# Where four small steps stand in a two-layer graph attention kernel: Q bias, ELU minimum, tanh of h and output bias

## The chip, the cores and the metric

The kernel runs on one core of one Trainium2 chip. The metric is the device time of one execution in microseconds. Times come from one profiled execution, whose span (first to last instruction) is 2480.4 us, and from the timed runs beside it. Engines are called PE (TensorE, the matrix engine), DVE (VectorE), ACT (ScalarE), POOL (GpSimd) and SP (which issues the DMAs).

## The reference, cut to what matters

128 graphs of 64 nodes with 768 features pass through two layers. Layer 0 is attention with 6 heads, masked by the adjacency matrix; layer 1 is graph attention with 12 heads, whose logits are a sum of a source term and a target term, behind a tanh.

```python
# layer 0
h = jnp.maximum(_layernorm(x, axis=-1), 0.0)
q, k, v = _heads(h @ Wq + bq), _heads(h @ Wk + bk), _heads(h @ Wv + bv)
scores = jnp.einsum('bhqd,bhkd->bhqk', q, k) / np.sqrt(HEAD_SIZE)
probs = jax.nn.softmax(scores + bias, axis=-1)
x = x + (ctx @ Wf + bf)                         # ctx = probs @ v
# layer 1
f = jnp.maximum(_layernorm(x, axis=-1), 0.0)
h = jnp.einsum('bnd,ade->bane', f, W)
th = jnp.tanh(h)
attn = jnp.einsum('bane,aeo->bano', th, w_src) + swapaxes(jnp.einsum('bane,aeo->bano', th, w_dst), 2, 3)
attn = softmax(jnp.where(~adj, -999.0, leaky_relu(attn, 0.2)))
out = jax.nn.elu(attn @ h + b)
gate = jax.nn.sigmoid(f @ H_w.T + H_b)
x = x + (gate * out + (1.0 - gate) * f)
```

## The kernel before

The 8192 nodes are cut into 32 groups (GROUPS) of 256 nodes: two tiles t = 0, 1 of 128 rows, each with two graphs. Every matrix product with float32 weights is done as three float16 products (high x high, high x low, low x high), so ACT makes a rounded high part of each operand and DVE the rest, the low part.

The groups run through a software pipeline of three stages. One step i works on three groups at once: layer 0 of group i (`now`), the first half of layer 1 of group j = i - 1 (`mid`), and the last half of layer 1 of group p = i - 2 (`last`). `nxt` says that group i + 1 exists, whose layer norm is already made. Steps 0, 1, 2 and 31, 32, 33 are written out; steps 3 to 30 are one hardware loop (L542), 28 passes. `second` is step 1, `closing` step 31, `early` on POOL and ACT means steps 2 to 30.

Each engine has its own function `one(i, ...)` and executes its instructions strictly in the order in which they stand there. Engines wait for each other by semaphores; a wait stops everything behind it on that engine. There is no scheduler: the written order is the order.

In one step PE does in this order: Q projection in two halves (`project_columns(WQ, ...)`, with the last form products of the output projection of group j between its pieces), `attend(0)` of group p, K half 0, `attend(1)`, K half 1, V tile 0, `scores`, V tile 1, `project_h(0)`, `project_h(1)`, `project_gate(0)`, the two `context`, `project_gate(1)` with `logit_operands` between its pieces, `logits`, four form products (L1033). The waits of PE that the prediction speaks of:

- `attend(1)` writes PSUM pair_att[1], where Q half 1 was, and waits for `q_ready` 2i + 2, which DVE gives with `biased_columns(1, ...)` of Q (L1261, bq_col).
- `project_h(t)` waits for `v_ready` (`low_values(t)`, L1386), `project_gate(t)` for `h_ready` (`h_low(t)`, L1446).
- `logit_operands` waits for `dst_terms_ready` (POOL, L2334) and for `g_ready` 2j + 1 (`gate_argument(0)`, L1520).
- `logits` waits for `logit_rhs_ready` (`spread_over_heads`, L1543, on DVE).

On DVE, `low_part(1, t, g)` (L1257) makes the low part of the layer norm of group j from what ACT wrote (L1885). `output_first`, `output_min`, `output_last` (L1298, L1311, L1318 to L1332) are the ELU and the gated sum of group p, tile by tile: POOL adds the head bias (`add_bias`, L2294) between `output_first` and `output_min`, and ACT does the exponential (L1931) between `output_min` and `output_last`. `variance(0, rows, i + 1)` (L1217 to L1230) and `offset` (L1235) belong to the layer norm of group i + 1; POOL's `power` (L2268) stands between them. Then come the softmax of layer 0 (`scaled_scores`, `shift0`, `normal0`, L1391 to L1416), `p0_low` (L1431), and for group j `h_low`, `h_source` (L1436) and `h_target` (L1441), `split_source_and_target` (L1530 to L1536), `gate_argument(0)`, `context_low` (L1452), four `whole_sums` (L1461 to L1471), `spread_over_heads`.

On ACT, `h_parts(t)` is `h_tanh(t)` (L1988) and `h_high(t)` (L1995) of group j, and L2170 writes the high part of the layer 0 probabilities, from which SP starts the transposes of `e0` and behind them those of the next group's layer norm (L590). `h_tanh(1)` waits for `dst_prod` of tile 0. On POOL, `products(t)` multiplies the tanh with the source and target weights (L2327, L2328) and needs `dst_ready` of tile 0 before tile 1; `target_terms` is L2334; `add_output_bias(t)` (L2370) adds the output bias to x1, which `keep` and the form sums of DVE use later; `add_h` is L2299.

The lines that the change touches are in these functions:

Of the kernel before, what the change touches and what calls it, by code (L numbers as in the profile page):

```python
# [81 lines left out]
def build_two_layer_gnn(nc, x, adj, wq, bq, wk, bk, wv, bv, wf, bf, wl, b1, w_src, w_dst, wg, bg, out):  # L82
# [13 lines left out]
    with ExitStack() as ctx:  # L96
# [452 lines left out]
        def _(sp):  # L549
# [48 lines left out]
            def one(i, now, mid, last, nxt):  # L598
                j, p = i - 1, i - 2
# [125 lines left out]
                        store_form(form, 0, t_high[form])  # L725
                if seven(i):
                    late_forms()
                if second:
                    sp.wait_ge(forms_stored, TERMS_STORED)
                    for form, (kh, nh) in ((B11, (0, 0)), (B12, (0, 1)), (B21, (1, 0)), (B22, (1, 1))):  # L730
                        for part in range(2):
                            store_form(form, part, quarter_of((w_hi, w_lo)[part][:, WF], kh, nh))
                if mid:
                    first_probabilities(j, j + 1)

            steps(sp, one)
            sp.wait_ge(out_stored, 2 * DMA * GROUPS)
# [416 lines left out]
        def _(dve):  # L1154
# [213 lines left out]
            def one(i, now, mid, last, nxt):  # L1368
                j, p = i - 1, i - 2
# [349 lines left out]
                    sum_and_invert(1, p)  # L1719
                if carried:  # L1720
                    offset(1, j)
                if now:
                    dve.wait_ge(q_psum, 2 * i + 2)
                    biased_columns(1, q_pair(i, 1), qt, bq_col, col(w_undo, WQ), q_ready)
                if mid:
                    low_part(1, 0, 2 * j + 1)
                    low_part(1, 1, 2 * j + 2)
                if isinstance(i, int) and i == 1:
                    dve.wait_ge(forms_stored, FIRST_LOW_STORED)
                    low_weight(WL, 0)  # L1730
# [18 lines left out]
                    biased_columns(1, pair_prj[1], kt, bk_col, col(w_undo, WK), k_ready)  # L1749
                if isinstance(i, int) and i == 1:  # L1750
                    low_weight(WG, 1)
                second = isinstance(i, int) and i == 1
                if nxt and not second:
                    dve.wait_ge(rows_loaded, DMA * (i + 2))
                    variance(0, rows, i + 1)
                if last:
                    output_min(1, p)
                    output_last(1, p)
                if nxt and not second:
                    offset(0, i + 1)  # L1760
# [111 lines left out]
        def _(act):  # L1872
# [97 lines left out]
            def one(i, now, mid, last, nxt):  # L1970
# [181 lines left out]
                elif now:  # L2152

                    early = nxt and not second
                    if early:
                        high_values(1)
                    else:
                        act.wait_ge(s_psum, 2 * i + 2)
                        zero_gaps()
                    act.wait_ge(shifted0, i + 1)  # L2160
                    nc.scalar.activation(p0, p0, ACT.Exp).then_inc(exp0_ready, 1)
                    if early:
                        act.wait_ge(s_psum, 2 * i + 2)
                        zero_gaps()
                    else:
                        high_values(1)
                    if early:
                        h_parts(0)
                    act.wait_ge(p0_ready, i + 1)
                    nc.scalar.activation(blocks(e0[0]), p0, ACT.Copy, scale=P_TOP).then_inc(p0_hi_made, 1)  # L2170
                if closing:
# [21 lines left out]
                if second:  # L2193
                    act.wait_ge(weight_ready, made_ready(WG, 1))
                if mid:
                    if second or not nxt:
                        h_parts(0)
                    if second:
                        normalise_next()
                    h_parts(1)  # L2200
# [40 lines left out]
        def _(pool):  # L2241
# [45 lines left out]
            def one(i, now, mid, last, nxt):  # L2287
# [85 lines left out]
                if mid:  # L2373
                    if not second:
                        keep_copy()
                    products(0)
                    products(1)
                    target_terms()
                    if early:
                        add_output_bias(0)  # L2380
                        add_output_bias(1)
                    after_held(pool, gaps_held, ct_psum, 2 * i + 2)
                    nc.gpsimd.memset(gaps(past_qt), 0.0).then_inc(p1_gaps, 1)
                    if not nxt:
                        nc.gpsimd.memset(gaps_in(end_flat), 0.0).then_inc(end_cleared, 1)
# [45 lines left out]
```

## Time and profile before

| | us |
|---|---|
| timed runs | 2482.23, 2485.25, 2485.33; median 2485.25 |
| profiled execution | 2482.23 |
| its span | 2480.4 |
| PE busy | 2436.2 (98%) |
| DVE busy | 2046.9 (83%) |
| ACT busy | 993.4 (40%) |
| POOL busy | 752.3 (30%) |
| DMA, mean share of 16 engines | 56% |

The span lies 1.8 us under the time of the same execution. In the chain of work that ended last PE holds 90%. Busy time of PE is modelled from pipelined matmuls, so it does not say that PE is at its peak, but an idle time of PE is one.

### The profile page before, as it was taken

What the parts mean: (1) busy time and instruction counts of PE and PEld (TensorE: products, weight loads), DVE (VectorE), ACT (ScalarE), POOL (GpSimd) and SP (SyncE); (2) the same over time, 40 slices, a digit from 0 to 9 for tenths busy, and PEclk for the clock granted to TensorE, in tenths of its full rate; (3) what the DMA queues carried; (4) which work ended last, traced back from release to release, by engine and by line L of the source; (5) the groups of instructions that cost most, each with busy time, mean ns of one, the idle gap of its engine ahead of it and who ended that gap; (6) DMA issues with size and microseconds to landing.
All of it is one profiled execution on the core that took longest, in us unless ns stands there. A gap on an engine that the chain in (4) does not pass through costs nothing.

```text
span 2480.4 us, 56765 instructions
## 1 busy us (share of the span) xinstructions
PE 2436.2 (98%) x22691; PEld 1739.6 (70%) x22691; DVE 2046.9 (83%) x3100; ACT 993.4 (40%) x1295; POOL 752.3 (30%) x531
## 2 busy tenths in 40 slices
PE   8899999999999999999999999999999999999997
PEld 6666777766777766777667777667777667777665
DVE  7877788888888888888888888888888888888878
ACT  6433433434343444343434333344334343334334
POOL 0223323323323233223233223333233233232331
PEclk9999999999999999999999999999999999999999
DMA  7365655555656555656555555555555556565542
GB/s 262 93 144 151 144 149 137 124 151 151 146 144 142 120 149 140 154 141 138 127 151 137 156 137 134 136 152 143 149 137 124 151 148 149 144 142 120 148 118 52
DMA packets 607737, 349.47 MB, mean 141 GB/s; under 512 B 516304, under 2 KB 533200, under 8 KB 607696
## 3 DMA queue, kind: packets, MB, share of 16 engines
q1 hardware_dynamic: 607696, 348.88, 55.9%
q8 instruction: 31, 0.51, 0.1%
q14 instruction: 10, 0.08, 0.0%
HBM read 172.60 MB, written 29.88 MB: 82 GB/s over the span
## 4 chain that ended last, share of the span: by engine, by line
PE 90%; DVE 5%; ACT 1%; issue 1%; DMA 1%; SPq 1%; POOL 0%; DVEq 0%; POOLq 0%
PE pair_prj L753 43%; PE pair_att L779 14%; PE pair_prj L779 14%; PE pair_prj L1033 12%; PE pair_att L795 3%; PE pair_att L878 2%; PE pair_att L894 1%; DVE w_lo L1211 1%; PE pair_att L940 1%; ACT w_hi L1881 0%; DMA arena<-in_L_gnn_Wq 0%; SPq L596 0%; DMA arena<-arena 0%; SPq L590 0%; DVE arena L1257 0%
## 5 line engine op out<-in xcount | busy, mean ns | idle before, releaser
L753 PE MATMUL pair_prj<-w_hi,arena 128*128 128x512 f16 (+1 forms) x4776 | 1121.7, 326 | 7.5 <-DVE arena L1452 3.8
L753 PE MATMUL pair_prj<-w_lo,arena 128*128 128x512 f16 (+1 forms) x2388 | 777.1, 325 | 0.0
L753 PEld LDWEIGHTS pair_prj<-w_hi,arena 128*128 128x128 f16 x4776 | 467.7, 98 | 313.7 <-DVE arena L1452 4.1
L779 PE MATMUL pair_prj<-arena,w_hi 128*128 128x256 f16 x2376 | 394.2, 273 | 2.4 <-issue 2.1
L779 PE MATMUL pair_att<-arena,w_hi 128*128 128x256 f16 x2160 | 360.0, 273 | 0.0
L753 PEld LDWEIGHTS pair_prj<-w_lo,arena 128*128 128x128 f16 x2388 | 234.0, 98 | 148.1 <-issue 0.3
L779 PE MATMUL pair_prj<-arena,w_lo 128*128 128x256 f16 x1188 | 324.7, 273 | 0.0
L779 PE MATMUL pair_att<-arena,w_lo 128*128 128x256 f16 x1080 | 294.4, 273 | 0.0
L2268 POOL TENSOR_TENSOR rstd<-var_eps,minus_half 128x2 f32<-128x2 f32 x62 | 73.5, 1185 | 719.7 <-DVE var_eps L1230 709.9
L2327 POOL TENSOR_TENSOR arena<-arena,src_row 128x768 f32<-128x768 f32 x62 | 122.8, 1981 | 431.8 <-ACT arena L1988 426.9
L1033 PE MATMUL pair_prj<-w_hi,arena 128*128 128x384 f16 x870 | 250.2, 326 | 0.0
L779 PEld LDWEIGHTS pair_prj<-arena,w_hi 128*128 128x128 f16 x2376 | 228.8, 98 | 29.2 <-issue 2.6
L1885 ACT ACTIVATE h_hi<-arena,shift,rstd 128x768 f16<-128x768 f32 x124 | 120.6, 1020 | 299.5 <-DVE shift L1235 299.5
L779 PEld LDWEIGHTS pair_att<-arena,w_hi 128*128 128x128 f16 x2160 | 211.3, 98 | 36.8
L1910 ACT ACTIVATE p_place<-p_place 128x768 f32<-128x768 f32 x62 | 52.4, 845 | 342.5 <-DVE p_place L1585 342.5
L1257 DVE TENSOR_TENSOR arena<-arena,h_hi 128x768 f16<-128x768 f32 x124 | 118.5, 986 | 66.2 <-ACT arena L1885 66.2
L2294 POOL TENSOR_TENSOR arena<-arena,b_row 128x768 f32<-128x768 f32 x60 | 108.6, 1810 | 196.8 <-DVE arena L1298 196.8
L2299 POOL TENSOR_TENSOR arena<-arena 128x768 f32<-128x768 f32 x60 | 108.7, 1812 | 172.9 <-ACT arena L1926 172.9
L1931 ACT ACTIVATE arena<-arena 128x768 f32<-128x768 f32 x60 | 50.6, 843 | 253.2 <-DVE arena L1311 253.2
L1496 DVE SCALAR_TENSOR_TENSOR arena<-pair_prj,w_undo,arena 128x384 f32<-128x384 f32 x203 | 124.4, 613 | 28.4 <-PE pair_prj L1033 28.4
L2328 POOL TENSOR_TENSOR arena<-arena,dst_row 128x768 f32<-128x768 f32 x62 | 132.9, 2143 | 0.0
L1885 ACT ACTIVATE arena<-arena,shift,rstd 128x768 f32<-128x768 f32 x128 | 123.8, 1013 | 10.0 <-DVE shift L1653 5.0
(243 smaller groups left out, 4009.1 us busy)
## 6 DMA issues: line engine op xcount, KB each, us to landing
w_hi<-forms SPq DMA_DIRECT2D x179, 288.0 KB, 4.3
w_lo<-forms SPq DMA_DIRECT2D x179, 288.0 KB, 4.8
arena<-in_x SPq DMA_DIRECT2D x63, 768.0 KB, 4.3
out<-arena SPq DMA_DIRECT2D x64, 384.0 KB, 2.3
arena<-arena SPq DMA_DIRECT2D x31, 768.0 KB, 3.6
arena<-arena SPq DMA_TRANSPOSE x372, 3.4
arena<-in_L_gnn_Wq SPq DMA_DIRECT2D x2, 1152.0 KB, 9.3
arena<-in_L_gnn_Wk SPq DMA_DIRECT2D x2, 1152.0 KB, 11.4
```

What stands on the lines that cost most here:

```text
L753: mm = nc.tensor.matmul(pair[:, lo:hi], lhs(a, k), weight(m, k, b)[:, lo:hi], start=(k == 0 and n == 0), stop=(k == KT - 1 and n == 2))
L779: mm = nc.tensor.matmul(pair[:, c * 256:(c + 1) * 256], weight(m, k, a)[:, o:o + P], (ht0_hi, ht0_lo)[b][:, k, :], start=(k == 0 and n == ...
L795: mm = nc.tensor.matmul(pair_att[t][:, c], pt[:, a, :], hv[:, t, c], start=(n == 0), stop=(n == 2))
L1033: mm = nc.tensor.matmul(place, terms[a][:, k, :], w, start=(opens and k == 0 and q == 0), stop=(k == 2 and q == 2), skip_group_check=not o ...
L1257: nc.vector.tensor_tensor(h_lo[:, t, :], rows[:, t, :], h_hi[:, t, :], ALU.subtract)\
L1496: nc.vector.scalar_tensor_tensor(x1[:, t, columns(half)], place, col(w_undo, WF), x1[:, t, columns(half)], ALU.mult, ALU.add).then_inc(x1_ ...
L1885: return nc.scalar.activation(dst[:, t, :], src[:, t, :], ACT.Relu, bias=shift[n][:, t:t + 1], scale=rstd[n][:, t:t + 1])
L2268: nc.gpsimd.tensor_tensor(rstd[n][:], var_eps[n][:], minus_half[:], ALU.pow).then_inc(rstd_ready[n], 1)
L2294: nc.gpsimd.tensor_tensor(o, o, b1_row[:].unsqueeze(1).broadcast_to([P, H1, E1]), ALU.add)\
L2299: nc.gpsimd.tensor_tensor(held(g)[:, t, :], held(g)[:, t, :], scratch(t, g)[2], ALU.add)\
L2327: nc.gpsimd.tensor_tensor(by_src, th, src_row[:], ALU.mult).then_inc(src_prod, 1)
L2328: nc.gpsimd.tensor_tensor(by_dst, th, dst_row[:], ALU.mult).then_inc(dst_prod, 1)
```

## The change

Nothing is computed in another way; instructions change places on their engines.

- DVE: the two `low_part(1, ...)` stand ahead of the bias of Q half 1 instead of behind it (all steps with `mid`), and `output_min(1, p)` stands ahead of `variance(0, rows, i + 1)` instead of behind it.
- ACT: in steps 2 to 30 `h_parts(0)` moves from ahead of the high part of the layer 0 probabilities (L2170) to behind it.
- POOL: in steps 2 to 30 `add_output_bias(0)` moves between `products(0)` and `products(1)`, and `add_output_bias(1)` between `products(1)` and `target_terms`; both stood behind `target_terms`.
- SP: `first_probabilities` stands ahead of the eight stores of step 1. In the other steps its place is the same.

```diff
--- before.py
+++ after.py
@@ -725,13 +725,13 @@
                         store_form(form, 0, t_high[form])
                 if seven(i):
                     late_forms()
+                if mid:
+                    first_probabilities(j, j + 1)
                 if second:
                     sp.wait_ge(forms_stored, TERMS_STORED)
                     for form, (kh, nh) in ((B11, (0, 0)), (B12, (0, 1)), (B21, (1, 0)), (B22, (1, 1))):
                         for part in range(2):
                             store_form(form, part, quarter_of((w_hi, w_lo)[part][:, WF], kh, nh))
-                if mid:
-                    first_probabilities(j, j + 1)
 
             steps(sp, one)
             sp.wait_ge(out_stored, 2 * DMA * GROUPS)
@@ -1719,12 +1719,12 @@
                     sum_and_invert(1, p)
                 if carried:
                     offset(1, j)
+                if mid:
+                    low_part(1, 0, 2 * j + 1)
+                    low_part(1, 1, 2 * j + 2)
                 if now:
                     dve.wait_ge(q_psum, 2 * i + 2)
                     biased_columns(1, q_pair(i, 1), qt, bq_col, col(w_undo, WQ), q_ready)
-                if mid:
-                    low_part(1, 0, 2 * j + 1)
-                    low_part(1, 1, 2 * j + 2)
                 if isinstance(i, int) and i == 1:
                     dve.wait_ge(forms_stored, FIRST_LOW_STORED)
                     low_weight(WL, 0)
@@ -1749,12 +1749,13 @@
                     biased_columns(1, pair_prj[1], kt, bk_col, col(w_undo, WK), k_ready)
                 if isinstance(i, int) and i == 1:
                     low_weight(WG, 1)
+                if last:
+                    output_min(1, p)
                 second = isinstance(i, int) and i == 1
                 if nxt and not second:
                     dve.wait_ge(rows_loaded, DMA * (i + 2))
                     variance(0, rows, i + 1)
                 if last:
-                    output_min(1, p)
                     output_last(1, p)
                 if nxt and not second:
                     offset(0, i + 1)
@@ -2164,8 +2165,6 @@
                         zero_gaps()
                     else:
                         high_values(1)
-                    if early:
-                        h_parts(0)
                     act.wait_ge(p0_ready, i + 1)
                     nc.scalar.activation(blocks(e0[0]), p0, ACT.Copy, scale=P_TOP).then_inc(p0_hi_made, 1)
                 if closing:
@@ -2193,8 +2192,7 @@
                 if second:
                     act.wait_ge(weight_ready, made_ready(WG, 1))
                 if mid:
-                    if second or not nxt:
-                        h_parts(0)
+                    h_parts(0)
                     if second:
                         normalise_next()
                     h_parts(1)
@@ -2374,11 +2372,12 @@
                     if not second:
                         keep_copy()
                     products(0)
-                    products(1)
-                    target_terms()
                     if early:
                         add_output_bias(0)
+                    products(1)
+                    if early:
                         add_output_bias(1)
+                    target_terms()
                     after_held(pool, gaps_held, ct_psum, 2 * i + 2)
                     nc.gpsimd.memset(gaps(past_qt), 0.0).then_inc(p1_gaps, 1)
                     if not nxt:
```

The order of PE is the same. On DVE in the loop, around the Q bias and the low parts of the layer norm (pair_att1 holds Q half 1, rinv1 is the softmax normaliser of group p), and around the ELU of tile 1:

```order
+L1257 TENSOR_TENSOR arena<-arena,h_hi 128x768
+L1726 REGISTER_ALU
+L1261 SCALAR_TENSOR_TENSOR arena<-pair_att1,w_undo,bq_col 128x768
 L1296 REGISTER_ALU
 L1298 TENSOR_TENSOR arena<-pair_att0,rinv1 128x768
@@ -275,9 +275,9 @@
 L1298 TENSOR_TENSOR arena<-pair_att1,rinv1 128x768
 L1261 SCALAR_TENSOR_TENSOR arena<-pair_prj1,w_undo,bk_col 128x768
-L1754 ISA
+L1311 TENSOR_SCALAR arena<-arena 128x768
+L1756 ISA
 L1217 BN_STATS bn_out0<-arena 128x6 x4
```

The Q bias (L1261, bq_col) has come behind the second low part (L1257), directly ahead of `output_first(0)` (L1298); the minimum (L1311) has come ahead of the layer norm statistics (L1217), right behind the K bias (bk_col).

ACT in the loop, before; L2161 is the exponential of layer 0, L1988 and L1995 the tanh and the high part of h, L2170 the high part of the probabilities:

```order
L2161 ACTIVATE p_place<-p_place 128x768
L2129 ACTIVATE arena<-zero 128x2x13x64
L1981 ISA
L1988 ACTIVATE arena<-pair_prj,w_undo 128x768
L1995 ACTIVATE arena<-pair_prj 128x768
L2170 ACTIVATE arena<-p_place 128x12x64
```

and of the change (lines are one or two numbers off: L2169 is the high part of the probabilities, L1989 and L1996 are the two of h):

```order
L2162 ACTIVATE p_place<-p_place 128x768
L2130 ACTIVATE arena<-zero 128x2x13x64
L2169 ACTIVATE arena<-p_place 128x12x64
L1982 ISA
L1989 ACTIVATE arena<-pair_prj,w_undo 128x768
L1996 ACTIVATE arena<-pair_prj 128x768
```

POOL in the loop, before; src_row and dst_row are the products, bf_row the output bias, in_graph the target terms:

```order
L2327 TENSOR_TENSOR arena<-arena,src_row 128x768
L2328 TENSOR_TENSOR arena<-arena,dst_row 128x768
L2327 TENSOR_TENSOR arena<-arena,src_row 128x768
L2328 TENSOR_TENSOR arena<-arena,dst_row 128x768
L2334 TENSOR_TENSOR dst_terms<-parts_place,in_graph 128x2x72
L2367 ISA
L2370 TENSOR_TENSOR arena<-arena,bf_row 128x768 x2
```

and of the change:

```order
L2325 TENSOR_TENSOR arena<-arena,src_row 128x768
L2326 TENSOR_TENSOR arena<-arena,dst_row 128x768
L2365 ISA
L2368 TENSOR_TENSOR arena<-arena,bf_row 128x768
L2325 TENSOR_TENSOR arena<-arena,src_row 128x768
L2326 TENSOR_TENSOR arena<-arena,dst_row 128x768
L2368 TENSOR_TENSOR arena<-arena,bf_row 128x768
L2332 TENSOR_TENSOR dst_terms<-parts_place,in_graph 128x2x72
```

One output bias (L2368) has come between the products of the two tiles and one ahead of the target terms.

## Rows read from the trace of the kernel before

**Rows 1.** Windows: one loop pass; columns are busy us of PE, PEld, DVE, ACT, POOL.
```profile
1078.21:1153.28 75.07, 74.92 (x697) 53.45 (x695) 62.50 (x97) 29.45 (x40) 23.56 (x16) 1.00 0.57 142
```
**Rows 2.** Chain of work in order of time, same pass: start us, us, what.
```profile
1105.92 23.50 PE pair_prj L753 x144
```
**Rows 3.** Timeline, weight loads of attend(1) and of logits: start us, us, what.
```profile
1091.31 1.20 PEld L795 LDWEIGHTS pair_att<-arena,p_place 128*128 128x128 f16 x36
...
1137.18 0.12 PEld L940 LDWEIGHTS pair_att<-arena,logit_lhs 128*128 128x128 bf16 x2 [0.53 <-issue]
```
**Rows 4.** Timeline, DVE and POOL around the Q bias, same pass.
```profile
1089.09 1.88 DVE L1257 TENSOR_TENSOR arena<-arena,h_hi 128x768 f16<-128x768 f32 x2 [2.09 <-ACT arena L1885]
...
1092.74 1.81 POOL L2294 TENSOR_TENSOR arena<-arena,b_row 128x768 f32<-128x768 f32 x1
```
**Rows 5.** Timeline, DVE around the minimum of tile 1, same pass.
```profile
1100.78 1.01 DVE L1261 SCALAR_TENSOR_TENSOR arena<-pair_prj,w_undo,bk_col 128x768 f32<-128x768 f32 x1
1101.70 1.93 DVE L1217 BATCH_NORM_STATS2 bn_out<-arena 128x6 f32<-128x384 f32 x4
...
1104.05 0.49 DVE L1230 TENSOR_SCALAR var_eps<-mean_var 128x2 f32<-128x2 f32 x1
1104.46 0.55 DVE L1311 TENSOR_SCALAR arena<-arena 128x768 f32<-128x768 f32 x1
1105.91 0.96 DVE L1318 SCALAR_TENSOR_TENSOR arena<-arena 128x768 f32<-128x768 f32 x1 [0.91 <-ACT arena L1931]
...
1109.84 0.95 DVE L1386 SCALAR_TENSOR_TENSOR p_place<-pair_prj,p_place 128x768 f16<-128x768 f32 x1
```
**Rows 6.** Timeline of step 31, where no statistics stand ahead of the minimum.
```profile
2376.59 1.01 DVE L1261 SCALAR_TENSOR_TENSOR arena<-pair_prj,w_undo,bk_col 128x768 f32<-128x768 f32 x1
...
2378.52 1.81 POOL L2299 TENSOR_TENSOR arena<-arena 128x768 f32<-128x768 f32 x1
2378.60 2.15 DVE L1311 TENSOR_SCALAR arena<-arena 128x768 f32<-128x768 f32 x1 [1.00 <-POOL arena L2294]
```
**Rows 7.** Timeline, end of the statistics and POOL's power: step 2, and the loop pass.
```profile
174.34 0.17 DVE L1230 TENSOR_SCALAR var_eps<-mean_var 128x2 f32<-128x2 f32 x1
...
174.59 0.70 POOL L2268 TENSOR_TENSOR rstd<-var_eps,minus_half 128x2 f32<-128x2 f32 x1 [16.82 <-DVE var_eps L1230]
...
1083.68 1.49 POOL L2268 TENSOR_TENSOR rstd<-var_eps,minus_half 128x2 f32<-128x2 f32 x1 [23.12 <-DVE var_eps L1230]
```
**Rows 8.** Timeline, ACT around the high part of the probabilities, same pass.
```profile
1117.76 0.90 ACT L1988 ACTIVATE arena<-pair_prj,w_undo 128x768 f32<-128x768 f32 x1 [1.12 <-PE pair_prj L753]
...
1119.31 0.84 ACT L2170 ACTIVATE arena<-p_place 128x768 f16<-128x768 f32 x1
```
**Rows 9.** Timeline, DVE and POOL beside each other there.
```profile
1118.31 0.96 DVE L1416 TENSOR_TENSOR p_place<-p_place,rinv 128x768 f32<-128x768 f32 x1
1118.74 2.20 POOL L2327 TENSOR_TENSOR arena<-arena,src_row 128x768 f32<-128x768 f32 x1 [12.86 <-ACT arena L1988]
1120.18 1.58 DVE L1431 SCALAR_TENSOR_TENSOR arena<-p_place,arena 128x768 f16<-128x768 f32 x1 [0.91 <-ACT arena L2170]
```
**Rows 10.** Timeline, POOL, same pass: a product of tile 1 and the first output bias.
```profile
1126.35 1.81 POOL L2328 TENSOR_TENSOR arena<-arena,dst_row 128x768 f32<-128x768 f32 x1
...
1130.61 1.82 POOL L2370 TENSOR_TENSOR arena<-arena,bf_row 128x768 f32<-128x768 f32 x1
```
**Rows 11.** Timeline, DVE from h_target(1) to the logits, same pass.
```profile
1128.20 0.95 DVE L1441 TENSOR_REDUCE src_dst<-arena 128x12 f32<-128x768 f32 x1
...
1130.07 1.01 DVE L1520 SCALAR_TENSOR_TENSOR arena<-pair_prj,w_undo,bg_row 128x768 f32<-128x768 f32 x1
1131.39 1.02 DVE L1452 SCALAR_TENSOR_TENSOR arena<-pair_att,arena 128x384 f16<-128x384 f32 x2 [0.31 <-ACT arena L2015]
1133.14 0.56 DVE L1461 TENSOR_TENSOR arena<-pair_att,arena 128x384 f32<-128x384 f32 x1 [0.73 <-DMA arena<-arena]
...
1135.14 1.81 DVE L1543 TENSOR_TENSOR arena<-pair_prj,of_head 128x768 bf16<-128x768 f32 x2
```

## The prediction

> **What bounds the kernel now.** I took the loop first, since 28 of the 34 steps are its passes, and read one pass, the one from 1078.2 to 1153.3 us. The view of windows says that PE is busy for 74.92 of its 75.07 us at a granted clock of 1.00, DVE for 62.50, ACT for 29.45 and POOL for 23.56 [rows 1]. So PE sets the time, and all its idle time of a pass together is 0.15 us. The chain of waits agrees: from V tile 1 to the first gate projection it is one run of 144 matmuls in 23.50 us without a wait, four blocks of 5.88 us [rows 2]. The single gap stands ahead of the logits, where PE waits for DVE's `spread_over_heads`; that instruction ends at 1136.95 and PE loads the logits' weights at 1137.18, so from the end of a DVE instruction to PE's weight load 0.23 us go by [rows 3, 11]. Two things follow. There is nearly nothing to win: 28 x 0.15 = 4.2 us in the loop. And an instruction that PE waits for costs its whole lateness once it is later than PE. So I read the timeline for each moved instruction and asked how late it and those behind it become.
>
> **Q bias behind the low parts (DVE).** The low parts wait 2.09 us for ACT's layer norm, which nothing here moves; they end at 1089.09 + 1.88 = 1090.97. The Q bias now follows, 1.01 long with an overlap of 0.09: it ends at 1091.89, and `attend(1)`, queued on PE behind K half 0, loads weights at 1092.12 instead of 1091.31 [rows 3 to 5]. Everything behind it on PE is 0.8 us late. `output_first(0)` is late by as much, but POOL's head bias for it started only at 1092.74, while the low part of this DVE order gives it 0.95 us by 1092.8: the ELU of tile 0 moves by less than 0.1.
>
> **The minimum ahead of the statistics (DVE).** Before, the K bias starts at 1100.78, the statistics fill 1101.70 to 1104.46, and the minimum takes 0.55, having its operand long since; the first instruction of `output_last(1)` starts at 1105.91, 5.13 after the K bias [rows 5]. The new order is on view in step 31, where no statistics are made: behind the K bias DVE waits 1.00 for POOL's head bias, and then the minimum takes 2.15, not 0.55, as POOL's `add_h` starts 0.08 ahead of it and runs until 2380.33. It ends at 2380.75, 4.16 after the start of the K bias [rows 6]. Queued behind it are the statistics, 2.76 long; 0.32 of that goes, as their last instruction took 0.49 beside POOL and takes 0.17 with POOL idle [rows 5, 7]. 4.16 + 2.44 = 6.60 instead of 5.13: `output_last(1)` is 1.5 us later. The exponential between them is hidden by the statistics. Bounds: 0 if the minimum took 0.55 as before (4.16 - 1.60 + 2.44 is below 5.13), 1.8 if the statistics keep their 0.49.
>
> That the minimum will be held again rests on this row. The Trainium skill, page "SBUF — State Buffer", section "Who interferes with whom", has the mechanism: DVE and GpSimd share a pair of ports under an exclusive lock, and who comes second stands still until the first instruction is over. The 2.15 of rows 6 agrees: it is the rest of `add_h` and then the minimum's own time.
>
> **POOL's power among the ELU instructions.** `power` waits for the last of the statistics. They now end 2.9 us later than before, when the minimum and the idle wait for the exponential stood behind them; now the four instructions of `output_last(1)` stand directly behind. Alone `power` takes 0.70, beside DVE's L1276 it took 1.49 [rows 7]: it waits for the running DVE instruction of 0.96 and then needs some 0.55 more, in which DVE's next instruction with two operands in SBUF is held. I take 0.4 for that hold, between 0 and 0.7; the row for the size of such a hold is `p0_low`, 1.58 where its kind takes 0.96, beside the products [rows 9]. By the same section of the Trainium skill's page "SBUF — State Buffer" the second stands still for the whole of the other's instruction; the hold would then be all of 0.55, and the time 28 x 0.15 = 4 us above mine, inside the case that I forecast.
>
> Together DVE is 1.5 + 0.4 = 1.9 us late behind the ELU. `low_values(0)`, from 1109.84 to 1110.79, ends at 1112.69, and `project_h(0)` can load weights at 1112.92 [rows 5]. PE would come to it at 1105.92 + 5.88 = 1111.80 before, so its lateness grows from 0.8 to 1.1 us.
>
> **h behind the high part of the probabilities (ACT).** This gains nothing. Before, the probabilities are ready when DVE's L1416 ends at 1119.27, and ACT starts the high part at 1119.31, its two instructions for h(0) just done [rows 8, 9]. The transposes that hang on it start no earlier. DVE being 1.9 late, the probabilities are ready at 1121.17, the high part runs from 1121.2 to 1122.05, and the tanh of tile 0, which ran at 1117.76, starts at 1122.0, 4.2 us later.
>
> **The output biases between the products (POOL).** The first product started at 1118.74, 0.08 behind the tanh, and now starts at 1122.95. Products and bias take 1.81 each, 1.77 apart [rows 9, 10]. Two products, one bias, two products: 5 x 1.77 = 8.85, end 1131.8. The tanh of tile 1 (it waits for the products of tile 0 at 1126.5) is hidden by the bias. Before, the last product ended at 1126.35 + 1.81 = 1128.16, so they are 3.65 late. DVE's L1441 starts at 1131.85 instead of 1128.20, and with the instructions behind it the gate argument of tile 0 ends at 1134.73 instead of 1131.08 [rows 11]; the wait of `logit_operands` for it, 1134.96, costs PE about another microsecond. The second bias stands ahead of the target terms but ends at 1133.6; with their 0.4 they come before that. The bias itself costs therefore 1.8 of the 3.65; what goes is the contention that made one product 2.20 and `p0_low` 1.58 [rows 9].
>
> **What reaches the logits.** DVE had 0.31 idle ahead of `context_low` and 0.73, waiting for a DMA, ahead of `whole_sums` [rows 11]. Of the 3.65, 1.04 is taken up there if what they wait for keeps pace. It does: PE's contexts and the transposes are 1.1 to 1.9 late, less than DVE. I take 1.2, as the overlaps of 0.09 come back too. 3.65 - 1.2 = 2.45: `whole_sums` at 1135.6, `spread_over_heads` to 1139.4, logits at 1139.64 instead of 1137.18. Behind the logits nothing of the change waits, and the next pass starts 2.45 later with all engines late alike.
>
> **Outside the loop.** The order of step 1 on SP only lets stores of weights pass a transpose. In steps 1, 2, 31 and the last two, pieces of the same kind stand where PE has waits of its own. I take +1, between 0 and 5 x 0.8 = 4.
>
> **The sum.** 28 x 2.45 = 68.6, and 1: 69.6 on the profiled execution's 2482.2 (span 2480.4 and 1.8 around it) is 2551.8. The median of the runs lies 3.0 above that execution, so the median would be 2554.9; I write 2553.
>
> **Rivals.**
> - `power` doesn't hold DVE: then the whole of 1.5 instead of 1.9 goes through, and the logits are 2.05 late. 57.4 + 1 + 2482.2 = 2540.6. For it: the power's operands are 128x2; against it: the 1.49 of rows 7 and the 0.49 of rows 5, which show that they do meet.
> - The minimum isn't held by `add_h`. In the loop it comes at the same distance from POOL's head bias as in step 31, which speaks against it; but which of the two is first is decided by 0.08 us. Then the ELU isn't late, the output biases on POOL move 2.2 into DVE's slack, and the Q bias is what is left, 0.85 a pass: 23.8 + 1 + 2482.2 = 2507.
> - More holds than I count, since everything behind the ELU comes to stand beside other POOL work: from 2.85 a pass, 79.8 + 1 + 2482.2 = 2563 and more.
> - The other side: the kernel gets faster. The 0.62 that `p0_low` loses beside the product [rows 9] goes, DVE is earlier at the logits, and PE's gap ahead of them closes. That gives at most 28 x 0.15 = 4 us, so 2478 for the profiled execution and 2481 for the median. It decides if the Q bias comes within 0.23 us of PE's need, that is if ACT's layer norm is 0.6 us earlier than in rows 4, and if the minimum neither waits nor is held. Nothing in the rows moves that layer norm.
> - No change, because all of it lies in slack that I misread: rows 1 speak against it, since PE has only 0.15 us.
>
> **How the numbers follow.** Forecast 0.70; `power` without a hold 0.10; minimum not held 0.06; more holds 0.09; faster 0.03; no change 0.02. The range leaves out the rival at 2507 and the two last: from 2536 (1.9 a pass, the ELU's lateness and nothing more) to 2566 (2.85 a pass, from the median). What a measurement of this kernel tells from no change is about 0.2%, 5 us. All cases but the last two are slower by more than that: slower 0.95, same 0.02, faster 0.03.
>
> **What the changed profile would show.** PE gets idle times in a pass of some 77.5 us: 0.8 at the weight load of `attend(1)`, released by the Q bias; 0.3 at `project_h(0)`; about 1.3 between there and the logits. L1311 of tile 1 takes 2.15 behind 1.00 idle, one of the ELU instructions some 1.4, the tanh of tile 0 starts behind the high part, and POOL goes from product to bias without idle time. If L1311 takes 0.55 or the first of PE's gaps isn't there, the sum is wrong at its root; if the loop pass is below 76.5, DVE's slack took more than I give it.

## The result and the profile after

| | before | after |
|---|---|---|
| median of the timed runs, us | 2483.74 (2481.3 to 2485.33) | 2551.71 (2551.19 to 2554.45) |
| ratio, 95% interval | | 1.0276 [1.0259, 1.0294] |
| profiled execution, its span, us | 2482.23, 2480.4 | 2553.28, 2551.5 |
| one loop pass, from `spread_over_heads` to `spread_over_heads`, us | 75.08 | 77.59 |
| busy PE, DVE, ACT, POOL, us | 2436.2, 2046.9, 993.4, 752.3 | 2456.2, 2082.1, 990.9, 742.3 |

The kernel became slower by 2.8%. The profiled execution grew by 71.1 us; the loop accounts for 28 x (77.59 - 75.08) = 70.3 of them, the steps outside it for the other 0.8.

The page of the changed kernel, busy time of the engines (us, share of the span, instructions):

```profile
PE 2456.2 (96%) x22691; PEld 1730.1 (68%) x22691; DVE 2082.1 (82%) x3100; ACT 990.9 (39%) x1295; POOL 742.3 (29%) x531
```

DVE's busy time rose by 35 us though it executes the same instructions. A hold is time in which an instruction has begun but stands still because POOL is using what it needs; the trace counts it as busy, so such a rise with unchanged work is a sign of holds. The window of one pass of the changed kernel, columns as in [rows 1]:

```profile
1105.00:1182.60 77.60, 75.54 (x697) 53.04 (x696) 63.77 (x97) 29.42 (x40) 23.15 (x16) 1.00 0.55 137
```

PE is now idle for 2.06 us of a pass where it was idle for 0.15, at the same granted clock. For whom it waits is told by the view of waits of PE over the whole run (us in total, times, longest):

```profile
PE pair_prj L919 <- DVE arena L1520: 37.8, 29, 1.3
PE pair_att L795 <- DVE arena L1261: 10.2, 27, 0.4
...
PE pair_prj L753 <- DVE arena L1446: 6.3, 28, 1.8
PE pair_att L940 <- DVE arena L1543: 6.2, 29, 0.8
```

In the order of the pass: the Q bias at `attend(1)` (0.4 each), `h_low` at the gates, the gate argument at `logit_operands` (1.3 each, the largest), `spread_over_heads` at the logits.

The timeline of the changed kernel in one pass; what stands beside it in [rows 4 to 11] is 26.72 us earlier on the clock, as the first low part was at 1089.09 and is at 1115.81. DVE:

```profile
1115.81 1.88 DVE L1257 TENSOR_TENSOR arena<-arena,h_hi 128x768 f16<-128x768 f32 x2 [3.01 <-ACT arena L1886]
1117.61 1.01 DVE L1261 SCALAR_TENSOR_TENSOR arena<-pair_att,w_undo,bq_col 128x768 f32<-128x768 f32 x1
...
1127.60 1.01 DVE L1261 SCALAR_TENSOR_TENSOR arena<-pair_prj,w_undo,bk_col 128x768 f32<-128x768 f32 x1
1129.60 2.15 DVE L1311 TENSOR_SCALAR arena<-arena 128x768 f32<-128x768 f32 x1 [0.99 <-POOL arena L2292]
1131.67 1.93 DVE L1217 BATCH_NORM_STATS2 bn_out<-arena 128x6 f32<-128x384 f32 x4
...
1134.01 0.17 DVE L1230 TENSOR_SCALAR var_eps<-mean_var 128x2 f32<-128x2 f32 x1
1134.09 0.95 DVE L1318 SCALAR_TENSOR_TENSOR arena<-arena 128x768 f32<-128x768 f32 x1
1135.08 0.96 DVE L1321 TENSOR_TENSOR arena<-arena 128x768 f32<-128x768 f32 x1
...
1138.03 0.95 DVE L1386 SCALAR_TENSOR_TENSOR p_place<-pair_prj,p_place 128x768 f16<-128x768 f32 x1
...
1148.38 0.96 DVE L1431 SCALAR_TENSOR_TENSOR arena<-p_place,arena 128x768 f16<-128x768 f32 x1 [0.91 <-ACT arena L2169]
...
1157.22 0.95 DVE L1446 SCALAR_TENSOR_TENSOR arena<-pair_prj,arena 128x768 f16<-128x768 f32 x1
1158.13 0.95 DVE L1441 TENSOR_REDUCE src_dst<-arena 128x12 f32<-128x768 f32 x1
1159.18 0.72 DVE L1530 CAST parts_place<-src_dst 128x48 bf16<-128x48 f32 x1
...
1160.53 1.01 DVE L1520 SCALAR_TENSOR_TENSOR arena<-pair_prj,w_undo,bg_row 128x768 f32<-128x768 f32 x1
1161.46 1.01 DVE L1452 SCALAR_TENSOR_TENSOR arena<-pair_att,arena 128x384 f16<-128x384 f32 x2
1162.39 0.55 DVE L1461 TENSOR_TENSOR arena<-pair_att,arena 128x384 f32<-128x384 f32 x1
```

POOL and ACT of the same pass:

```profile
1129.52 1.81 POOL L2297 TENSOR_TENSOR arena<-arena 128x768 f32<-128x768 f32 x1
1134.26 1.34 POOL L2266 TENSOR_TENSOR rstd<-var_eps,minus_half 128x2 f32<-128x2 f32 x1 [2.93 <-DVE var_eps L1230]
...
1149.21 1.81 POOL L2325 TENSOR_TENSOR arena<-arena,src_row 128x768 f32<-128x768 f32 x1 [12.97 <-ACT arena L1989]
...
1156.29 1.80 POOL L2326 TENSOR_TENSOR arena<-arena,dst_row 128x768 f32<-128x768 f32 x1
1158.06 1.80 POOL L2368 TENSOR_TENSOR arena<-arena,bf_row 128x768 f32<-128x768 f32 x1
```

```profile
1147.50 0.84 ACT L2169 ACTIVATE arena<-p_place 128x768 f16<-128x768 f32 x1 [2.66 <-DVE p_place L1416]
1148.25 0.89 ACT L1989 ACTIVATE arena<-pair_prj,w_undo 128x768 f32<-128x768 f32 x1
```

And PE's weight loads in this pass, those of `attend(1)` and of `logit_operands`:

```profile
1118.67 1.10 PEld L795 LDWEIGHTS pair_att<-arena,p_place 128*128 128x128 f16 x36 [0.66 <-DVE arena L1261]
...
1161.66 0.13 PEld L919 LDWEIGHTS pair_prj<-node_eye,dst_terms 128*128 128x128 bf16 x2 [1.57 <-POOL dst_terms L2332]
```

The chain goes through these rows: `add_h` (L2297) starts 0.08 ahead of the minimum and holds it to 2.15; `low_values(0)` (L1386) is 22.22 behind the low part instead of 20.75; the tanh (L1989) waits behind L2169; the last product ends at 1158.09; the gate argument at 1161.54, and with it `logit_operands`. The trace names POOL's L2332 as the releaser of that weight load; L2332 ended at 1161.12 (1160.69 and 0.43), 0.5 ahead of it, and the gate argument at 1161.54, 0.1 ahead, so the gate argument is what came last. DVE's two idle times of [rows 11], 0.31 and 0.73, are gone: that slack is used up.

### The profile page after: what moved, and what is told of

Read it like the earlier page. It is cut to its first block, busy times and chain, and to the rows that moved or that the text cites. A ratio compares the mean times of both kernels' runs of the same rounds, so it can differ in the third digit from the quotient of the medians.

```text
span 2551.5 us, 56765 instructions
## 1 busy us (share of the span) xinstructions
PE 2456.2 (96%) x22691; PEld 1730.1 (68%) x22691; DVE 2082.1 (82%) x3100; ACT 990.9 (39%) x1295; POOL 742.3 (29%) x531
## 4 chain that ended last, share of the span: by engine, by line
DVE 32%; PE 26%; issue 21%; POOL 13%; ACT 5%; DMA 1%; SPq 0%; DVEq 0%; POOLq 0%; ACTq 0%
PE pair_prj L1033 10%; PE pair_prj L753 8%; PE pair_att L779 5%; DVE bn_out L1217 5%; POOL arena L2292 4%; POOL arena L2325 4%; DVE arena L1329 2%; ACT arena L1886 2%; DVE arena L1321 2%; DVE arena L1318 2%; POOL arena L2297 2%; DVE sum L1282 2%; POOL arena L2326 2%; DVE arena L1261 2%; ACT h_hi L1886 1%
## 5 line engine op out<-in xcount | busy, mean ns | idle before, releaser
L2266 POOL TENSOR_TENSOR rstd<-var_eps,minus_half 128x2 f32<-128x2 f32 x62 | 84.8, 1368 | 867.4 <-DVE var_eps L1230 860.0
L2325 POOL TENSOR_TENSOR arena<-arena,src_row 128x768 f32<-128x768 f32 x62 | 112.1, 1807 | 397.9 <-ACT arena L1989 393.0
L1257 DVE TENSOR_TENSOR arena<-arena,h_hi 128x768 f16<-128x768 f32 x124 | 118.6, 987 | 93.7 <-ACT arena L1886 93.7
L2297 POOL TENSOR_TENSOR arena<-arena 128x768 f32<-128x768 f32 x60 | 109.0, 1817 | 173.0 <-ACT arena L1927 173.0
L1311 DVE TENSOR_SCALAR arena<-arena 128x768 f32<-128x768 f32 x60 | 81.0, 1349 | 86.5 <-POOL arena L2292 86.5
```

Source lines behind the costliest of these rows:

```text
L1257: nc.vector.tensor_tensor(h_lo[:, t, :], rows[:, t, :], h_hi[:, t, :], ALU.subtract)\
L1311: nc.vector.tensor_scalar(s2, s1, 0.0, None, ALU.min).then_inc(o_min, 1)
L2266: nc.gpsimd.tensor_tensor(rstd[n][:], var_eps[n][:], minus_half[:], ALU.pow).then_inc(rstd_ready[n], 1)
L2297: nc.gpsimd.tensor_tensor(held(g)[:, t, :], held(g)[:, t, :], scratch(t, g)[2], ALU.add)\
L2325: nc.gpsimd.tensor_tensor(by_src, th, src_row[:], ALU.mult).then_inc(src_prod, 1)
```

## The experiments

The letters of the table: Q is the Q bias behind the low parts, M the minimum ahead of the statistics, T the tanh of h behind the high part, B the output biases between the products. The pass is read from two neighbouring `spread_over_heads` of the trace; with B alone single passes scatter (74.96 to 75.22 in bias_only), and the table has the mean over the loop, which is 75.07 in the kernel before. The move on SP is only in the whole change and in the two kernels made from it, short_add and late_bias1; it acts outside the loop alone, where the whole change costs 0.8 us.

| kernel | moved | pass, us | median, us | ratio to before |
|---|---|---|---|---|
| before | none | 75.08 | 2483.6 to 2485.8 | 1 |
| bias_only, both_biases | B | 75.04, 75.02 | 2481.87, 2480.69 | 0.9988, 0.9988 [0.9978, 0.9997] |
| qbias_only | Q | 75.62 | 2501.51 | 1.0067 [1.0050, 1.0084] |
| tanh_only | T | 76.21 | 2514.49 | 1.0120 [1.0103, 1.0137] |
| min_only | M | 77.68 | 2557.51 | 1.0293 [1.0276, 1.0311] |
| without_min | Q T B | 76.21 | 2514.71 | 1.0124 [1.0107, 1.0140] |
| without_qbias | M T B | 77.50 | 2549.54 | 1.0262 [1.0245, 1.0279] |
| without_tanh | Q M B | 77.78 | 2558.25 | 1.0298 [1.0281, 1.0315] |
| after | Q M T B | 77.59 | 2551.71 | 1.0276 [1.0259, 1.0294] |

**Each part alone.** First Q:

```diff
+                if mid:
+                    low_part(1, 0, 2 * j + 1)
+                    low_part(1, 1, 2 * j + 2)
                 if now:
                     dve.wait_ge(q_psum, 2 * i + 2)
                     biased_columns(1, q_pair(i, 1), qt, bq_col, col(w_undo, WQ), q_ready)
-                if mid:
-                    low_part(1, 0, 2 * j + 1)
-                    low_part(1, 1, 2 * j + 2)
```

> Before, with the Q bias behind the low parts alone. My theory: attend(1) is loaded 0.8 us late in each of 28 passes and most of it reaches the end of the pass, 0.7 a pass: about 2484 + 19 = 2503 (2499 to 2508), and PE shows an idle time of about 0.7 released by the Q bias. Rival: DVE's and PE's order absorb it before the logits, then 2484 to 2487.

Measured 2501.51, 1.0067. A pass grew by 0.54. The weight load of `attend(1)` in the trace of this kernel:

```profile
1102.24 1.10 PEld L795 LDWEIGHTS pair_att<-arena,p_place 128*128 128x128 f16 x36 [0.66 <-DVE arena L1261]
```

0.66 of idle weight loading, as in the whole change; the mechanism stands, its price is 0.54 and not 0.7. The rival is out: what is behind `attend(1)` does not absorb it.

T, the two lines of ACT:

```diff
                         high_values(1)
-                    if early:
-                        h_parts(0)
                     act.wait_ge(p0_ready, i + 1)
...
                 if mid:
-                    if second or not nxt:
-                        h_parts(0)
+                    h_parts(0)
```

> Before, with the tanh of h behind the high part of the probabilities alone. My theory: the high part starts no earlier than before, the tanh of tile 0 starts 2.3 us later, the products on POOL with it; what of their contention with DVE goes gives part back, and 1.1 us a pass reaches the logits: about 2514 (2502 to 2522). Rival: the slack of 1.04 on DVE ahead of the logits takes it all, then 2484 to 2490.

Measured 2514.49, 1.0120, a pass 1.13 longer. The time is the expected one, but the way to it is another. ACT, and behind it DVE and POOL, in this kernel:

```profile
1131.08 0.84 ACT L2168 ACTIVATE arena<-p_place 128x768 f16<-128x768 f32 x1 [2.66 <-DVE p_place L1416]
1131.83 0.88 ACT L1988 ACTIVATE arena<-pair_prj,w_undo 128x768 f32<-128x768 f32 x1
...
1144.83 0.55 DVE L1461 TENSOR_TENSOR arena<-pair_att,arena 128x384 f32<-128x384 f32 x1
...
1145.29 1.82 POOL L2367 TENSOR_TENSOR arena<-arena,bf_row 128x768 f32<-128x768 f32 x1
1145.76 1.77 DVE L1468 TENSOR_TENSOR arena<-arena 128x384 f32<-128x384 f32 x1
```

ACT stands idle for 2.66 us until DVE's L1416 is done, with the tanh behind it in the queue. Put ahead, as before, the tanh and the high part of h lay just in this idle time [rows 8]. From there the gate argument becomes 1.13 late. But DVE's slack takes all of that up, as the rival said: the first `whole_sums` (L1461) starts 43.97 behind the low part, and 44.05 in the kernel before. What the pass pays for comes behind it. The output biases (L2367) are on POOL, and they start as late as the gate argument, while DVE's L1468, a sum of two operands in SBUF, has kept its place. In the kernel before it starts at 1134.08, when the second bias has 0.11 us left; here L1468 starts at 1145.76, the second bias runs until 1147.11, and L1468 takes 1.77 instead of 0.55. In 26 passes of the loop its median is 1.72, against 0.62 before. PE waits in the loop at one place only, the logits, 34.6 us in all; it never waits for the gate argument. So the forecast of 1.1 was met by luck: it was to be lateness that goes through, and the rows show a new hold of about the same size. No run shortens this bias by itself; with the biases moved as well (`without_min`, below) L1468 takes 0.55.

B, the two biases of POOL:

```diff
                     products(0)
+                    if early:
+                        add_output_bias(0)
                     products(1)
-                    target_terms()
                     if early:
-                        add_output_bias(0)
                         add_output_bias(1)
+                    target_terms()
```

> Before, with the output biases between the products alone. My theory: the products of tile 1 wait for their tanh anyway and the bias fills much of that time; DVE is up to 1.0 us later at the gate argument, which its slack of 1.04 takes up: 2481 to 2486. Rival: the bias is on the path with its 1.8 us, of which 0.8 is left over: 2506.

Measured 2481.87, 0.9988 [0.9979, 0.9998]; timed again:

> Before, with both output biases between the products, timed again for its difference from before: 2 to 4 us faster (28 x 0.07 to 0.15). Rival: no difference, and the first timing of it was chance.

Measured 2480.69, 0.9988 [0.9978, 0.9997]. Twice the same ratio, so 3 us faster, 0.1%: under what I called distinguishable for one measurement of this kernel, but clear in each interval. The first bias fills POOL's wait for the tanh of tile 1. The gate argument starts 1.10 late, also because L1530 is held here too (0.72), and `whole_sums` is no later than before: DVE's slack ahead of the logits takes it up. L1468 takes 0.55 in every pass, as no output bias runs beside it any more. The mean pass is shorter by 0.03 to 0.05, which is 1 to 1.5 us of the 3; where the rest comes from is not shown. Of the kernels that compute everything this is the only one whose interval lies below 1.

M, the minimum of tile 1:

```diff
+                if last:
+                    output_min(1, p)
                 second = isinstance(i, int) and i == 1
                 if nxt and not second:
                     dve.wait_ge(rows_loaded, DMA * (i + 2))
                     variance(0, rows, i + 1)
                 if last:
-                    output_min(1, p)
                     output_last(1, p)
```

> Before, with the minimum of tile 1 ahead of the statistics alone. My theory: L1311 waits 1.0 and is held to 2.15, DVE is 1.5 us late behind the ELU, and since the products still start at their old time, they now hold DVE's normaliser product L1416 and p0_low as well: 2.7 us a pass, about 2560 (2545 to 2572), more than the whole change. Rival A: the lateness is 1.5 and DVE's slack of 1.04 takes most of it: 2484 + 28 x 0.5 = 2498. Rival B: 1.5 goes through whole: 2526.

Measured 2557.51, 1.0293: more than the whole change, as forecast. DVE of this kernel:

```profile
1132.45 2.15 DVE L1311 TENSOR_SCALAR arena<-arena 128x768 f32<-128x768 f32 x1 [0.99 <-POOL arena L2295]
...
1149.36 2.27 DVE L1416 TENSOR_TENSOR p_place<-p_place,rinv 128x768 f32<-128x768 f32 x1
...
1152.54 1.57 DVE L1431 SCALAR_TENSOR_TENSOR arena<-p_place,arena 128x768 f16<-128x768 f32 x1 [0.91 <-ACT arena L2171]
```

Three holds in a row. The third was there before [rows 9]. The first makes DVE 1.4 late; being late, the normaliser product L1416 comes behind the start of POOL's product, which starts at 1149.00, only 0.6 later in the pass than before, and is held too: 2.27 instead of 0.96. 1.4 + 1.3 = 2.7, of which 2.60 reach the end of the pass. A lateness of 1.4 so became one of 2.6, because DVE moved further than the instruction of POOL beside it, and the order of the two starts changed.

**The whole change less one part.** What is taken back is the diff above, read backwards.

> The change without its minimum (Q bias, tanh and biases stay). My theory: the costs don't add. The lateness from the Q bias on PE and that from the tanh on DVE lie beside each other, the larger one shows, 1.2 a pass: 2517 (2508 to 2524). Rival: they add, 0.6 + 1.1 - 0.1 = 1.6 a pass: 2529.

Measured 2514.71, 1.0124. Its pass of 76.21 is that of T alone, but this is chance, not the same cost. With the biases moved, L1468 is not held here (0.55 in every pass). Instead the gate argument is 2.36 late, from the tanh, the first bias and L1530 (0.73) together; 1.2 of that is taken up, and 1.1 reaches the logits. PE's idle time now stands at `attend(1)`, at `logit_operands` and at the logits. That the Q bias lies beside this lateness of DVE and adds nothing agrees with these rows, but no run takes it out of this kernel; `without_qbias` does it for the whole change.

> The change without its Q bias. My theory: the 0.8 at attend(1) lies wholly inside the lateness of DVE, so nothing comes back: 2549 to 2552. Rival: it comes back as it was paid alone, 16 to 18 us: 2535.

Measured 2549.54, 1.0262: 2 us below the whole change (0.09 a pass), not 17. The expectation held.

> The change with the tanh of h back ahead of the high part. My theory: the products start 2.9 us earlier and now hold the probabilities' last product (L1416) and p0_low, as in the minimum alone, which costs as much as the earlier products give: 2557 (2551 to 2564). Rival: the tanh costs what it cost alone, 29 us, and comes back: 2523.

Measured 2558.25, 1.0298: above the whole change by 6.5. In this kernel too L1416 takes 2.27 and L1431 1.58. The move of the tanh, which alone costs 29 us, saves 6.5 once the others have been made, since it takes the products away from these two instructions; and the hold of L1468 that it paid for alone is not there, as the biases have left that place. The four prices alone, 0.54 + 1.13 + 2.60 - 0.04 = 4.23 a pass, are no sum for the whole, which costs 2.51.

**The hold of the minimum.** Is it the hold, or the wait for the head bias, or the statistics behind the minimum? POOL's `add_h` of tile 1 was made short:

```diff
-                if last:
-                    add_h(1, p)
+                if last:
+                    add_h(1, p, 12)
```

where the last argument is the number of columns that it adds.

> Before, with the minimum ahead of the statistics alone, and POOL's add_h of tile 1 adding 12 of its 768 columns, so the output lacks that part. My theory: without the hold the early minimum costs nothing, as DVE waited for the exponential anyway: 2484 (2480 to 2490), against 2557.5 with the whole add_h. Rival: the 1.0 of waiting for the head bias and the statistics behind it cost by themselves: 2500 or more.

Measured 2480.6, 0.9986 [0.9976, 0.9996]: 77 us below the same kernel with the whole `add_h`. DVE of this kernel:

```profile
1103.03 0.56 DVE L1311 TENSOR_SCALAR arena<-arena 128x768 f32<-128x768 f32 x1 [1.00 <-POOL arena L2295]
1105.93 0.95 DVE L1318 SCALAR_TENSOR_TENSOR arena<-arena 128x768 f32<-128x768 f32 x1
...
2378.74 0.56 DVE L1311 TENSOR_SCALAR arena<-arena 128x768 f32<-128x768 f32 x1 [1.00 <-POOL arena L2295]
```

The wait of 1.00 is still there, the statistics still stand between, the minimum takes 0.56, and all the cost is gone. So the price of the moved minimum is its hold of 1.6 us and what follows from it, nothing else. In the whole change:

> The whole change, but POOL's add_h of tile 1 adds 12 of its 768 columns, so the output lacks that part. My theory: the minimum loses its 1.6 us of hold, DVE is on time behind the ELU, and what is left is the tanh: 1.05 a pass, 2513 (2505 to 2520). Rival: the minimum's price is its wait for the head bias and the order of the statistics; then the hold is in the shadow of something else and the time stays above 2540.

Measured 2504.57, 1.0083 [1.0066, 1.0099]: the hold is worth 47 us there. That is 8 us below my 2513, just outside the range at its lower end. Against without_min (2514.71, a pass of 76.21), which keeps the old place of the minimum, the pass of 76.01 gives 28 x 0.2 = 5.6 us: L1416 comes 29.11 behind the low part instead of 29.33, as `output_last(1)` no longer waits 0.91 for the exponential [rows 5]. The rest lies outside the loop, as in min_short_add, whose pass is 75.07 and whose time is yet 3.7 below before. About 2 us of it come from step 31, where the kernel before already held the minimum to 2.15 [rows 6]: with the short `add_h` it takes 0.56 there (the last row above), and the profiled execution is 2.1 us shorter from the logits of step 30 to its end, and 2.0 shorter in short_add against without_min. The 2 us that are left are within what the timed runs scatter.

**The hold of the cast.** In the changed kernel L1530 takes 0.72 beside the second output bias, which started at 1158.06. With this bias back behind the target terms:

```diff
                     products(1)
-                    if early:
-                        add_output_bias(1)
                     target_terms()
+                    if early:
+                        add_output_bias(1)
```

> The whole change, but the second output bias is back behind the target terms. My theory: in the changed kernel this bias holds DVE's first cast of the source and target terms (L1530, 0.72 instead of 0.19) on the path to the logits; 0.5 a pass comes back, 2552 - 15 = 2537 (2533 to 2543). Rival: the products and the first bias set the time, the cast's hold lies beside another wait: 2549 to 2553.

Measured 2537.75, 1.0208 [1.0191, 1.0225]. A pass is 77.06, so 0.53 came back, which is 0.72 - 0.19. The row of DVE in this kernel:

```profile
1154.32 0.19 DVE L1530 CAST parts_place<-src_dst 128x48 bf16<-128x48 f32 x1
```

The same position of the bias in the kernel before, to see if it betters the version with both:

> Before, with only the first output bias between the products; the second stays behind the target terms. My theory: the bias fills POOL's wait for the tanh of tile 1, DVE's first cast is no longer held (0.19), and PE's gap of 0.15 ahead of the logits closes in each pass: 28 x 0.07 to 0.15 = 2 to 4 us below before, 2480 to 2482.5, as with both biases moved, since PE has nothing further to give in a pass. Rival: the cast's hold was still costing the version with both, then this one is 10 us or more below before.

Measured 2482.44, 0.9995 [0.9986, 1.0004], against 0.9988 of both biases moved; the intervals overlap. The cast takes 0.19 here and 0.73 with both moved, and the mean pass is 75.01 against 75.02. The rival, 10 us or more, is out: where DVE has slack, the cast's hold costs nothing. By itself this kernel can't be told from no change.

## Why the prediction was right, and where its steps were not

The median is 2551.7 against 2553 forecast; for the profiled execution the sum gave 2551.8, and it took 2553.3. The mechanism is as forecast in the main, but two terms were wrong, and by luck their errors cancel. For the median the sum gave 2554.9; the 2553 that I wrote has no working, and the median came out 1.6 below the profiled execution where I had put it 3.0 above.

- **Bound and shape.** PE has 0.15 us to give in a pass: no version wins more than about 3 us. Costs come by lateness that exceeds the slack: so it is in the whole change. In `tanh_only` the slack took the lateness up and a new hold behind it set the price.
- **Q bias, 0.8 on PE.** The place is right, the size 0.66 idle ahead of the weight load, 0.54 a pass alone. The term that was too large is the 0.23 between DVE's end and PE's load, taken from the logits: here the Q bias ends at 1118.62 and the load starts at 1118.67, 0.05 later. It doesn't matter to the sum, since `without_qbias` gives back only 2 us.
- **Minimum, +1.5.** It waits 0.99, takes 2.15, and `low_values(0)` comes 1.47 later than before, if measured from the low part. `min_short_add` shows that the hold is the whole cause. The Trainium skill, page "SBUF — State Buffer", section "Who interferes with whom", has this as an exclusive lock. The row of L1311 agrees and gives 1.59 us of standing still against 0.56 of work.
- **Power holds DVE for 0.4: wrong.** `power` fell among the ELU instructions as said and took 1.34 instead of 0.94, so POOL waited; but L1321, next on DVE, took its 0.96. The two rows that the prediction set against this rival did not bear on it: in one `power` itself is the slow one (1.49), in the other the instruction that holds DVE (0.49) is `add_h`; neither shows `power` holding DVE. By the Trainium skill, page "SBUF — State Buffer", section "Who interferes with whom", who issues first has the ports for the whole instruction, so L1321 would have stood still for 0.55 by my estimate; the trace does not agree, and the measurement decides. DVE was 1.5 late, not 1.9, the tanh of tile 0 3.8 and not 4.2, and the products 3.2 and not 3.65. That was the step of my first rival, and its mechanism is the true one; its time of 2540.6 didn't come, owing to the next point.
- **Second output bias, costs nothing ahead of the target terms: wrong.** The working looked only at whether POOL would be free for the target terms in time. That the bias runs beside DVE's four small instructions was not looked at. L1530 was held for 0.53, and the gate argument ended 3.74 late (forecast 3.65). `late_bias1` returns 14 us for it; 28 x 0.53 is 14.8. The forecast had 0.4 too much at one place and 0.5 too little at another.
- **High part of the probabilities: gains nothing.** L2169 starts right behind L1416, with ACT idle for 2.66: confirmed. Alone this move costs 29 us, by a hold of L1468 that the whole change does not have. That it saves 6.5 inside the whole change wasn't in the prediction, which never priced the other three moves with the tanh at its old place.
- **Slack taken up, 1.2.** 3.74 late at the gate argument, 2.53 at `whole_sums`: 1.21.
- **Outside the loop, +1.** 0.8.
- **Signs that I named.** The 1.00 and 2.15, the tanh behind the high part and POOL without idle time came; the pass is 77.59 (77.5 forecast). The gaps in PE's weight loads are 0.66 at `attend(1)`, 0.23 at `project_h(0)`, 0.17 and 0.29 at the gates and 1.57 at `logit_operands`. "One of the ELU instructions some 1.4" didn't come.

Open is what decides that `power` waits for DVE and doesn't make it wait. No run moved it to another place alone.

## What to carry to other kernels

When an instruction moves earlier on DVE, look in the trace of POOL for what runs at its new place, since an instruction that took 0.55 can take 2.15 there; then look once more at what the resulting lateness puts beside POOL further on. Costs of moves do not add: price them together, each on the schedule that the others leave, and test the whole less one part, as a part that costs 29 us alone may save 6 in company. Two kernels with the same pass need not pay for the same thing (here 76.21, once by a hold and once by lateness), so follow the lateness from row to row up to the engine that bounds before you name a cause. Where the bounding engine has 0.15 us of idle time in 75, a reordering can win no more than that, and what makes its operands later than the slack in front of them is paid on every pass.

## What the hardware showed that I had not expected

- A cast on DVE of 128x48 elements with one operand in SBUF is held by POOL's addition: 0.72 to 0.73 beside it, 0.19 without it, at the same place of the pass.
- POOL's power on 128x2 elements did the opposite: 0.94 before, 1.34 among the ELU instructions, and DVE's two-operand instruction that started in it took 0.96 as ever.
- A sum on DVE of 128x384 elements with both operands in SBUF (L1468) took 1.52 to 1.77 in the loop of `tanh_only`, beside POOL's output biases, and 0.55 where these had been moved away.
- DVE's reductions and its instruction with a PSUM operand were not held: L1441 starts at 1158.13, 0.07 behind the bias, and takes 0.95; L1446, started at 1157.22 beside the last product, takes 0.95.
- From the end of a DVE instruction to PE's weight load went 0.05 us at the Q bias and 0.23 at the logits.
